# Probabilities turned by VectorE, a new order of the slots, and inverse roots on GpSimd in a local-attention kernel

## The chip, the cores and the metric

The kernel runs on one core of a Trainium2 chip. The metric is the device time of one execution in microseconds (us); lower is better. All data are 32-bit floats apart from masks and the first attention's split operands.

## What is computed

A batch of 8 sequences of 512 tokens with 128 channels goes through a layernorm. Its result feeds a causal attention with 16 heads of 8 channels, and a stack of 6 layers. The outputs of the two are added to the input. The stack takes nearly all the time, and the change is in it alone. One layer is, cut to what matters:

```python
x = shift_tokens(x)                       # half of the channels move by one token
q, k, v = split_heads(x @ Wqkv)           # 16 heads of 64
q = rotary(l2norm(q) * q_scale); k = rotary_inverse(l2norm(k) * k_scale)
# windows of 32 tokens: each looks at its own 32 keys and the 32 before
sim = masked(q @ k.T * 8)                 # key i-32 .. i only
out = softmax(sim) @ v
x = out @ Wo + x
y = layernorm(shift_tokens(x)) * g + b
x = (y @ W1a + b1a) * gelu(y @ W1g + b1g) @ W2 + b2 + x
```

## The kernel before, in words

The stack is the function `layers`. A unit is one pair of heads of one sequence in one layer: 6 x 8 x 8 = 384 units. The five engines each have a program written out by hand, and all run over the same slots (384 units and some to drain). In slot s an engine does one stage each of several units: the stage with lag L works on unit s - L. Engines meet only through semaphores. The 8 banks of PSUM (512 columns each) are named by `RAW_A, RAW_B, TURN, SCORE, Z_A, Z_B, OUT, FFN` (L577).

The stages of a unit are these.
- TensorE's `project` (L690) makes q and k of 512 tokens in the two RAW banks: four matmuls of 256 columns, each of which the trace shows as two.
- ScalarE squares them (L933), VectorE multiplies them by rotary tables into `rot_a` and `rot_b` (`multiply`, L1068) and sums the squares (`add_squares`, L1086). GpSimd adds the two rotary parts (`rotate`, L1255).
- The inverse norms come from `invert_norms` (L1094): VectorE does 11 small dependent steps on 128x32 numbers, once for two units, spread over a slot. The iterate is kept in the first columns of RAW_A. GpSimd then multiplies by the norms (`scale`, L1263).
- TensorE turns q and then k by transposes into the one bank TURN (`turn`, L708). ScalarE copies each out (L935 to L947); k is copied in two halves of 64 partitions, with zeros beside them, so that one score matmul serves both heads.
- `scores` (L733) adds to a mask in bank SCORE: 16 matmuls, each with 32 query columns as weights over all 128 partitions, and 128 moving columns. Every matmul of 32-bit floats shows as two, hence 32.
- VectorE takes the maxima and subtracts them (L1120, L1128), ScalarE does the exponential (L958), VectorE sums and inverts (L1137, L1145), GpSimd weighs (`weigh`, L1273).
- TensorE turns the probabilities (`turn_probs`, L748) back into bank SCORE and ScalarE copies them to `probs_t` (L919).
- The values are not projected: the probabilities weigh the rows of x itself, and the product of the value and output weights (`m_of`) is applied afterwards. For this TensorE turns windows of 64 keys of x (`turn_windows`, L722; ScalarE copies them, L949). `values` (L761) has 8 matmuls of 64 rows and 128 moving columns for four units' probabilities (a group of 4 pairs); ScalarE copies `z_t` (L964), and `project_out` (L776) applies `m_of` with 8 matmuls of 128 columns.

A sequence whose attention is done goes through its feed-forward part in 11 slots, one step in each; these steps lie between the stages in every engine's program (`ffn_first` and `ffn_second` on TensorE). Its inverse standard deviation takes 10 small steps of VectorE on 128x4 numbers (`invert_variance`, L1172), and GpSimd spreads the result (L1281).

The order in a slot before, on TensorE (L892):

```python
project(0), project(1), turn q, scores, values, turn k,
ffn_first, project_out, turn_windows, turn_probs, ffn_second
```

GpSimd's order (L1290) is rotate, weigh, spread_rows, scale. The weights of a layer are loaded by SyncE ahead of time.

Of the kernel before, what the change touches and what calls it, by code (L numbers as in the profile page):

```python
# [11 lines left out]
BF16 = mybir.dt.bfloat16  # L12
# [14 lines left out]
W = 32  # L27
# [482 lines left out]
def layers(nc, w_qkv, w_vt, q_scale, k_scale, w_o, w_1, w_2, columns, rotary, window_mask, state, ident, psum):  # L510
# [8 lines left out]
    TURN_LAG, SCORE_LAG, WEIGH_LAG, P_LAG, COPY_LAG, VALUE_LAG, OUT_LAG = 4, 5, 6, 7, 8, 11, 12  # L519
    KEYS_LAG, ADD_LAG, NORM_LAG, SCALE_LAG = 3, 1, 2, 3  # L520
# [4 lines left out]
    PAD = GK + W  # L525
    M_BATCH = 4
    STEPS = NEWTON + 1
    WQK_LOADS, M_LOADS, FFN_LOADS = 16 * 2, 16 * 2, 16 * (2 + len(FB))

    with ExitStack() as ctx:  # L530
# [16 lines left out]
        mask = sb("mask", [P, N], BF16)  # L547
# [9 lines left out]
        ntmp = sb("norm_tmp", [P, 32])  # L557
        q_t = sb("q_t", [P, 2, N])
        k_t = sb("k_t", [P, 2, 2, W + N])
# [4 lines left out]
        probs_t = sb("probs_t", [P, 2, NW, GROUP, W])  # L564
        windows = sb("windows", [P, 2, NW + 2, C])
        z_t = sb("z_t", [P, 2, 2, GROUP, P])
# [5 lines left out]
        ftmp = sb("rstd_tmp", [P, NT])  # L572
# [4 lines left out]
        RAW_A, RAW_B, TURN, SCORE, Z_A, Z_B, OUT, FFN = range(8)  # L577
# [11 lines left out]
        windows_turned, windows_ready = sem("windows_turned"), sem("windows_ready")  # L589
        scored, maxed, centred, exped = sem("scored"), sem("maxed"), sem("centred"), sem("exped")  # L590
        added_up, inverted, weighed = sem("added_up"), sem("inverted"), sem("weighed")
        p_turned, p_ready = sem("p_turned"), sem("p_ready")
# [4 lines left out]
        rstd_step, rows_ready, rows_turned = sem("rstd_step"), sem("rows_ready"), sem("rows_turned")  # L597
# [35 lines left out]
        def window_part(u):  # L633

            if u.pair == 0:
                return 0, 4, 2 * GK
            return 2 * u.pair + 2, 2, 2 * GK if u.pair < PAIRS - 1 else GK

# [8 lines left out]
        def _(sp):  # L647
            for dst, src in ((base[:], rotary), (sq[:, 0, :N], window_mask)):
                sp.dma_start(dst, src).then_inc(consts_loaded, 16)
# [37 lines left out]
        def _(pe):  # L687
            pe.wait_ge(consts_set, CONSTS)

            def project(u, half):  # L690
# [8 lines left out]
                if half == 0 and u.g % 2 and u.g >= 3:  # L699
                    pe.wait_ge(norm_step, STEPS * ((u.g - 1) // 2))  # L700
# [7 lines left out]
            def turn(u, j):  # L708
# [3 lines left out]
                if j == 0:  # L712
                    pe.wait_ge(scaled, u.g + 1)
                    pe.wait_ge(windows_ready, u.g + 1)
                else:
                    pe.wait_ge(q_ready, u.g + 1)
                src = rot_a[:, u.a_buf].rearrange("p (t a d) -> p t a d", t=NT, a=2)
                for t in range(NT):
                    last = pe.transpose(psum[:, TURN, t * P:(t + 1) * P], src[:, t, j, :], ident[:])  # L719
                last.then_inc((q_turned, k_turned)[j], 1)  # L720

            def turn_windows(u):  # L722

                if u is None:
                    return
                need(pe, k_ready, u.g)
                first, count, keys = window_part(u)
                for i in range(count):
                    w0 = W * (first + i)
                    last = pe.transpose(psum[:keys, TURN, i * P:(i + 1) * P], xs[:, u.n % 2, w0:w0 + keys], ident[:])  # L730
                last.then_inc(windows_turned, 1)

            def scores(u):  # L733
# [4 lines left out]
                need(pe, p_ready, u.g - 2)  # L738
                pe.matmul(psum[:, SCORE, :], identb[:], mask[:], start=True, stop=True)
                for t in range(NT):  # L740
                    for w in range(4):
                        q0 = t * P + w * W
                        last = pe.matmul(psum[W * w:W * w + W, SCORE, t * P:(t + 1) * P],  # L743
                                         q_t[:, u.two, q0:q0 + W], k_t[:, u.two, :, q0:q0 + GK],
                                         start=False, stop=True, skip_group_check=True)
                last.then_inc(scored, 1)

            def turn_probs(u):  # L748
# [3 lines left out]
                pe.wait_ge(weighed, u.g + 1)  # L752
                if u.g + 2 < TOTAL:
                    pe.wait_ge(centred, u.g + 3)
                else:
                    pe.wait_ge(p_ready, u.g)
                for t in range(NT):
# [651 lines left out]
```

## Time and profile before

| | us |
|---|---|
| median of 3 runs | 4243.76 (4228.45 to 4245.14) |
| the profiled execution's own time | 4244.28 |
| its span, first to last instruction | 4242.4 |
| granted clock of TensorE, mean | 0.97 of full speed |

In the profile each engine's busy time is a share of the span. TensorE has two rows, PE (matmuls) and PEld (weight loads, which run beside them). A matmul row's duration holds the time to fill and drain the array, so that neighbours overlap: the distance from one start to the next tells the cost, not the duration. The first 600 us or so are the layernorm and the causal attention. From 1000 to 4000 us the stack runs evenly, and readings are taken there. Waits of an engine are listed by what ended them.

### The profile page before, as it was taken

Reading aid. Unit: us, or ns where it says so; the run is one execution under the profiler, and the core shown is the slowest. Engines: PE = TensorE matmul, PEld = TensorE weight load, DVE = VectorE, ACT = ScalarE, POOL = GpSimd, SP = SyncE. Lnnn points to the kernel's source line nnn. Section 1 sums busy time; section 2 is a strip of 40 time slices with the busy share of each in tenths; the row PEclk is TensorE's granted clock in tenths of the full one; section 3 lists DMA queues with packets and bytes.
Section 4 is the critical chain, followed back from the end, with each engine's and each line's share of the span. In section 5 each row is a group of like instructions: output and inputs, shape, how many; then the busy total and the mean of one; then the engine's idle time right before and its main releaser. Section 6 shows DMA issues by size and latency. Waiting matters only on the chain. (4 is left out here: it accounts for less than half of the span.)

```text
span 4242.4 us, 100433 instructions
## 1 busy us (share of the span) xinstructions
PE 3844.9 (91%) x39104; PEld 3131.6 (74%) x39488; DVE 3137.8 (74%) x7181; ACT 2717.4 (64%) x4894; POOL 2073.3 (49%) x1217
## 2 busy tenths in 40 slices
PE   3778778999999999999999999999999999999997
PEld 2555546877787877778787777778787787778774
DVE  5655538877777878777787777787777777878772
ACT  0344446767677676767677676767767676776763
POOL 1000016655565655555565555655555555656550
PEclk7888889999999999999999999999999999999998
DMA  3222210000000000000000000000000000000000
GB/s 109 74 69 80 58 35 11 2 2 2 12 2 2 16 2 2 12 2 17 2 2 7 7 2 16 2 2 12 2 16 2 2 7 7 2 7 2 2 2 20
DMA packets 70627, 66.46 MB, mean 16 GB/s; under 512 B 5374, under 2 KB 65020, under 8 KB 70140
## 3 DMA queue, kind: packets, MB, share of 16 engines
q1 hardware_dynamic: 70156, 60.00, 5.1%
q8 instruction: 317, 5.19, 0.5%
q14 instruction: 154, 1.26, 0.1%
HBM read 38.76 MB, written 21.23 MB: 14 GB/s over the span
## 5 line engine op out<-in xcount | busy, mean ns | idle before, releaser
L1261 POOL TENSOR_TENSOR rot_a<-rot_a,rot_b 128x1024 f32<-128x1024 f32 x384 | 907.9, 2364 | 347.7 <-DVE rot_b L1082 347.4
L1278 POOL TENSOR_TENSOR probs<-probs,rden 128x512 f32<-128x512 f32 x384 | 401.1, 1044 | 1146.2 <-DVE rden L1150 1146.2
L1082 DVE TENSOR_TENSOR rot_a<-psum,rotary_table 128x512 f32<-128x512 f32 x768 | 525.7, 685 | 411.3 <-ACT sq L933 409.9
L703 PE MATMUL psum<-wqk,xs 128*128 128x256 f32 x3072 | 746.3, 386 | 83.7 <-ACT xs L917 61.8
L788 PEld LDWEIGHTS psum<-z_t,m_of 128*128 128x128 f32 x6144 | 734.4, 192 | 116.0 <-issue 114.4
L970 ACT COPY z_t<-psum 128x512 f32<-128x512 f32 x768 | 412.4, 589 | 624.7 <-PE psum L770 624.7
L788 PE MATMUL psum<-z_t,m_of 128*128 128x128 f32 x6144 | 749.6, 275 | 0.0
L703 PEld LDWEIGHTS psum<-wqk,xs 128*128 128x128 f32 x3072 | 570.0, 192 | 225.6 <-issue 87.8
L1270 POOL TENSOR_TENSOR rot_a<-rot_a,rnorm 128x1024 f32<-128x1024 f32 x384 | 731.5, 1905 | 0.0
L933 ACT ACTIVATE sq<-psum 128x512 f32<-128x512 f32 x768 | 449.9, 602 | 279.4 <-PE psum L703 279.0
L719 PE MATMUL psum<-ident,rot_a 128*128 128x128 f32 x3072 | 484.7, 280 | 47.1 <-ACT windows L955 46.4
L1082 DVE TENSOR_TENSOR rot_b<-psum,rotary_table 128x512 f32<-128x512 f32 x768 | 522.2, 680 | 0.0
L743 PE MATMUL psum<-k_t,q_t 128*32 128x128 f32 x12288 | 415.9, 276 | 60.9 <-issue 8.5
L1091 DVE TENSOR_REDUCE norm_sums<-sq 128x16 f32<-128x1024 f32 x384 | 465.0, 1211 | 0.7 <-DVE rnorm L1066 0.5
L719 PEld LDWEIGHTS psum<-ident,rot_a 128*128 128x128 f32 x3072 | 349.7, 141 | 145.4 <-issue 64.9
L770 PE MATMUL psum<-probs_t,windows 64*128 64x128 f32 x6144 | 446.7, 285 | 0.0
L770 PEld LDWEIGHTS psum<-probs_t,windows 64*128 64x128 f32 x6144 | 373.1, 187 | 77.1 <-issue 76.1
L743 PEld LDWEIGHTS psum<-k_t,q_t 128*32 128x32 f32 x12288 | 312.6, 110 | 118.7 <-issue 118.6
L281 PE MATMUL psum<-att_stacked 74*128 74x128 bf16 (+5 forms) x1792 | 283.3, 269 | 82.1 <-DVE att_top L454 68.4
L454 DVE TENSOR_REDUCE att_top<-psum 128x1 f32<-128x512 f32 (+3 forms) x512 | 216.8, 483 | 151.1 <-PE psum L281 150.5
L1250 POOL TENSOR_TENSOR rotary_table<-rotary_base,scales 128x512 f32<-128x512 f32 x12 | 15.1, 1280 | 552.9 <-DMA scales<-k_scale 552.9
L393 ACT ACTIVATE att_probs_t<-psum 128x512 f32<-128x512 f32 (+1 forms) x384 | 174.6, 532 | 170.7 <-PE psum L281 170.1
(130 smaller groups left out, 5883.4 us busy)
## 6 DMA issues: line engine op xcount, KB each, us to landing
att_scratch<-att_parts SPq DMA_DIRECT2D x48, 384.0 KB, 3.3
att_stacked<-att_scratch SPq DMA_DIRECT2D x32, 576.0 KB
wqk<-w_qkv SPq DMA_DIRECT2D x24, 256.0 KB, 3.3
wvt<-w_vt SPq DMA_DIRECT2D x6, 512.0 KB, 4.8
wo<-w_o SPq DMA_DIRECT2D x6, 512.0 KB, 5.9
out<-x_rows SPq DMA_DIRECT2D x8, 256.0 KB, 3.4
w<-w SPq DMA_DIRECT2D x6, 341.0 KB
w<-w SPq DMA_DIRECT2D x12, 64.0 KB
```

Source lines behind the costliest of these rows:

```text
L703: last = pe.matmul(psum[:, RAW_A + half, i * 2 * P:(i + 1) * 2 * P], xs[:, u.n % 2, PAD + t * P:PAD + (t + 1) * P], wqk[:, u.pair].rearran ...
L719: last = pe.transpose(psum[:, TURN, t * P:(t + 1) * P], src[:, t, j, :], ident[:])
L743: last = pe.matmul(psum[W * w:W * w + W, SCORE, t * P:(t + 1) * P], q_t[:, u.two, q0:q0 + W], k_t[:, u.two, :, q0:q0 + GK], start=False, s ...
L770: last = pe.matmul(psum[:, Z_A + h, w * P:(w + 1) * P], windows[rows, u.n % 2, 4 * u.member + w + 2 - 2 * h, :], probs_t[rows, u.group % 2 ...
L788: last = pe.matmul(psum[:, OUT, u.member * P:(u.member + 1) * P], m_of[:, u.layer % 2, h, GROUP * second + i, :], z_t[:, u.two, h, i, :], ...
L933: act.square(sq[:, u.two, half * N:(half + 1) * N], psum[:, RAW_A + half, :]).then_inc(squared[half], 1)
L970: last = act.copy(z_t[:, u.two, h].rearrange("p a (w q) -> p w a q", w=4), psum[:, Z_A + h, :].rearrange("p (w a q) -> p w a q", w=4, a=GR ...
L1082: last = dve.tensor_tensor(dst.rearrange("p (a h d) -> p a h d", a=4, h=2), raw_v, tab.unsqueeze(2).broadcast_to([P, 4, 2, DH]), ALU.mult)
L1091: dve.tensor_reduce(sums[:, (u.g // 2) % 2, 16 * u.two:16 * u.two + 16], sq[:, u.two, :].rearrange("p (a d) -> p a d", d=DH), AX.X, ALU.ad ...
L1261: pool.tensor_tensor(a, a, b[:, :, ::-1, :], ALU.add).then_inc(rotated, 1)
L1270: pool.tensor_tensor(a, a, rnorm[:, (u.g // 2) % 4, 16 * u.two:16 * u.two + 16].unsqueeze(2) .broadcast_to([P, 16, DH]), ALU.mult).then_in ...
L1278: pool.tensor_tensor(p, p, rden[:, u.two, :].unsqueeze(2).broadcast_to([P, 8, GK]), ALU.mult) \
```

## The change

It touches `layers` and the mask's shape.
- **Probabilities.** `turn_probs` leaves TensorE: VectorE transposes blocks of 32x32 from `probs` straight into `probs_t`. ScalarE's copy of them goes.
- **Scores.** They are made per head: 64 rows (one head's channels), 32 weight columns and 64 moving columns, in two banks of 256 columns. 32 matmuls (64 in the trace's count) take the place of 16; the mask comes as two matmuls of 256 columns. `k_t` no longer has zeros, and one copy of 128 partitions takes the place of two.
- **Values.** Four windows' keys lie in four groups of 32 partitions, and 8 matmuls of 32 rows and 256 moving columns (`own` is the window itself or the one before) write four banks. `turn_windows` becomes `turn_rows`: one transpose in each unit.
- **Banks.** Four banks (2 to 5) are shared: q and k in 2 and 3, the scores in 4 and 5; later in the slot the values in the first halves of all four. `take_shared` and new waits in `turn`, `scores` and `values` guard this.
- **Order of the slot on TensorE.** Scores, turn q, turn k, project, ffn_first, turn_rows, values, project_out, ffn_second. Value and output lags fall from 11 and 12 to 10 and 11.
- **Roots.** The norms' inverse roots move to GpSimd: 12 steps for two units, 6 in one slot and 6 in the next. The inverse standard deviation moves too: 11 steps for a sequence, in one slot.

```diff
-    TURN_LAG, SCORE_LAG, WEIGH_LAG, P_LAG, COPY_LAG, VALUE_LAG, OUT_LAG = 4, 5, 6, 7, 8, 11, 12
-    KEYS_LAG, ADD_LAG, NORM_LAG, SCALE_LAG = 3, 1, 2, 3
+    TURN_LAG, SCORE_LAG, WEIGH_LAG, VALUE_LAG, OUT_LAG = 4, 5, 6, 10, 11
+    KEYS_LAG, ADD_LAG, NORM_LAG, SCALE_LAG = 5, 1, 2, 3
...
             def turn(u, j):
...
                 if j == 0:
                     pe.wait_ge(scaled, u.g + 1)
-                    pe.wait_ge(windows_ready, u.g + 1)
-                else:
-                    pe.wait_ge(q_ready, u.g + 1)
+                    need(pe, z_ready, 2 * (u.g + TURN_LAG - VALUE_LAG))
+                    need(pe, rows_ready, u.g + TURN_LAG - KEYS_LAG)
...
+            def take_shared(s):
...
+                if s - TURN_LAG < TOTAL:
+                    pe.wait_ge(k_ready, s - TURN_LAG + 1)
...
             def scores(u):
...
                 pe.wait_ge(k_ready, u.g + 1)
-                need(pe, p_ready, u.g - 2)
+                need(pe, z_ready, 2 * (u.g + SCORE_LAG - VALUE_LAG) - 1)
...
                 for t in range(NT):
                     for w in range(4):
...
+                        for h in range(2):
+                            q0, rows = t * P + w * W, slice(DH * h, DH * h + DH)
+                            last = pe.matmul(psum[W * w:W * w + W, SCORE + h, t * GK:(t + 1) * GK],
+                                             q_t[rows, u.two, q0:q0 + W], k_t[rows, u.two, q0:q0 + GK],
+                                             start=False, stop=True, skip_group_check=True)
...
+            def values(u, s):
...
+                pe.wait_ge(p_turned, GROUP * (u.group + 1))
+                if s - SCORE_LAG < TOTAL:
+                    pe.wait_ge(centred, s - SCORE_LAG + 1)
+                for own in range(2):
+                    for w in range(4):
+                        rows = slice(W * w, W * w + W)
+                        last = pe.matmul(psum[:, SHARED + w, 0:N // 2], rows_of[rows, u.n % 2, u.member, own, :],
+                                         probs_t[rows, u.group % 2, 2 * u.member + own].rearrange("p a h q -> p (a h q)"),
+                                         start=own == 0, stop=own == 1)
...
             for s in range(SLOTS):
+                scores(unit_at(s, SCORE_LAG))
+                turn(unit_at(s, TURN_LAG), 0)
+                turn(unit_at(s, TURN_LAG), 1)
                 project(unit_at(s, 0), 0)
                 project(unit_at(s, 0), 1)
...
                 ffn_first(s)
+                take_shared(s)
+                turn_rows(unit_at(s, KEYS_LAG))
+                values(unit_at(s, VALUE_LAG), s)
                 project_out(unit_at(s, OUT_LAG))
...
             for s in range(SLOTS):
...
                 row_maxima(unit_at(s, SCORE_LAG))
...
                 centre(unit_at(s, SCORE_LAG))
...
+                turn_probs(unit_at(s, WEIGH_LAG))
+                add_squares(unit_at(s, ADD_LAG))
+                add_up(unit_at(s, SCORE_LAG))
+                invert_sums(unit_at(s, SCORE_LAG))
                 gate_hidden(batch_at(s, 8), 0)
                 gate_hidden(batch_at(s, 9), 2)
...
+                multiply(unit_at(s, 0), 0)
+                multiply(unit_at(s, 0), 1)
...
+            def norm_roots(u, first, count):
...
+                for i in range(first, first + count):
+                    if i == 0:
+                        pool.wait_ge(summed, 2 * k + 2)
+                    else:
+                        pool.wait_ge(norm_step, STEPS * k + i)
+                    root_step(i, rnorm[:, k % 4, :], sums[:, k % 2, :], ntmp[:, 0, :], ntmp[:, 1, :]).then_inc(norm_step, 1)
...
             for s in range(SLOTS):
                 rotate(unit_at(s, ADD_LAG))
-                weigh(unit_at(s, WEIGH_LAG))
-                spread_rows(batch_at(s, 4))
+                norm_roots(unit_at(s, NORM_LAG + 1), 6, STEPS - 6)
                 scale(unit_at(s, SCALE_LAG))
+                norm_roots(unit_at(s, NORM_LAG), 0, 6)
+                weigh(unit_at(s, SCORE_LAG))
+                variance_roots(batch_at(s, 3))
+                spread_rows(batch_at(s, 3))
```

The new functions that this calls are `turn_probs` on VectorE, one `dve.transpose` for a unit that waits on `weighed`, and `root_step` on GpSimd, whose 12 steps are each one `tensor_scalar` or `tensor_tensor` on 128x32 (norms) or, without the first, 128x4 (variances). Each waits on the semaphore of the one before.

## Rows read from the trace of the kernel before

**Rows 1.** The page's part 1: busy time, share of the span, instructions.
```profile
PE 3844.9 (91%) x39104; PEld 3131.6 (74%) x39488; DVE 3137.8 (74%) x7181; ACT 2717.4 (64%) x4894; POOL 2073.3 (49%) x1217
```

**Rows 2.** Busy time of every engine in the even stretch: window, its length, busy (instructions).
```profile
core 0: us, PE busy (x) PEld busy (x) DVE busy (x) ACT busy (x) POOL busy (x), PEclk, DMA share, GB/s
1000.00:4000.00 3000.00, 2857.57 (x29471) 2386.28 (x29788) 2361.97 (x5448) 2111.77 (x3753) 1739.15 (x1024) 1.00 0.02 6
```

**Rows 3.** Groups of instructions by line in that stretch, TensorE's turns that change.
```profile
L758 PE MATMUL psum<-ident,probs 128*128 128x128 f32 x1300 | 195.1, 273 | 0.0
...
L730 PE MATMUL psum<-ident,xs 128*128 128x128 f32 x730 | 139.2, 281 | 0.0
```

**Rows 4.** Who waited for whom in that stretch: us in total, times, longest.
```profile
POOL probs L1278 <- DVE rden L1150: 973.1, 325, 5.1
ACT z_t L970 <- PE psum L770: 526.4, 325, 1.7
...
PE psum L703 <- ACT xs L917: 53.9, 41, 1.3
...
PE psum L719 <- ACT windows L955: 39.5, 35, 1.1
```

**Rows 5.** Timeline of TensorE's matmuls over one slot: start us, us, instruction.
```profile
2004.41 1.89 PE L703 MATMUL psum<-wqk,xs 128*128 128x256 f32 x8
2006.14 0.60 PE L719 MATMUL psum<-ident,rot_a 128*128 128x128 f32 x4
2006.89 1.08 PE L743 MATMUL psum<-k_t,q_t 128*32 128x128 f32 x32
2007.90 1.16 PE L770 MATMUL psum<-probs_t,windows 64*128 64x128 f32 x16
2008.99 0.66 PE L719 MATMUL psum<-ident,rot_a 128*128 128x128 f32 x4
...
2010.34 1.95 PE L788 MATMUL psum<-z_t,m_of 128*128 128x128 f32 x16
2012.12 0.60 PE L730 MATMUL psum<-ident,xs 128*128 128x128 f32 x4
2012.56 0.60 PE L758 MATMUL psum<-ident,probs 128*128 128x128 f32 x4
2013.00 0.81 PE L703 MATMUL psum<-wqk,xs 128*128 128x256 f32 x3
```

**Rows 6.** Groups by line over the span: GpSimd's four operations, VectorE's largest sum.
```profile
L1261 POOL TENSOR_TENSOR rot_a<-rot_a,rot_b 128x1024 f32<-128x1024 f32 x384 | 907.9, 2364 | 347.7 <-DVE rot_b L1082 347.4
...
L1270 POOL TENSOR_TENSOR rot_a<-rot_a,rnorm 128x1024 f32<-128x1024 f32 x384 | 731.5, 1905 | 0.0
...
L1091 DVE TENSOR_REDUCE norm_sums<-sq 128x16 f32<-128x1024 f32 x384 | 465.0, 1211 | 0.7 <-DVE rnorm L1066 0.5
...
L1278 POOL TENSOR_TENSOR probs<-probs,rden 128x512 f32<-128x512 f32 x384 | 401.1, 1044 | 1146.2 <-DVE rden L1150 1146.2
...
L1286 POOL COPY rstd_rows<-rstd 128x512 f32<-128x512 f32 x48 | 29.4, 612 | 42.4 <-DVE rstd L1066 42.4
```

**Rows 7.** Timeline of all engines near that slot: VectorE, GpSimd and ScalarE instructions.
```profile
2004.56 0.20 DVE L1150 RECIPROCAL rden<-den 128x8 f32<-128x8 f32 x1
...
2004.84 1.04 POOL L1278 TENSOR_TENSOR probs<-probs,rden 128x512 f32<-128x512 f32 x1 [2.36 <-DVE rden L1150]
...
2008.51 0.68 DVE L1125 TENSOR_REDUCE score_max<-psum 128x8 f32<-128x512 f32 x1
...
2009.11 1.07 ACT L970 COPY z_t<-psum 128x512 f32<-128x512 f32 x2 [1.69 <-PE psum L770]
2009.22 0.69 DVE L1133 TENSOR_TENSOR probs<-psum,score_max 128x512 f32<-128x512 f32 x1
```

**Rows 8.** Busy time in 1000 to 4000 us of instructions on the norms' temporary.
```profile
1000.00:4000.00 3000.00, 271.32 (x1467) 1.00 0.02 6
```

**Rows 9.** The same for the variance's temporary.
```profile
1000.00:4000.00 3000.00, 57.18 (x369) 1.00 0.02 6
```

More of the change, by code:

```diff
@@ L546, in layers @@
         scales = sb("scales", [P, 2, DH])
-        mask = sb("mask", [P, N], BF16)
+        mask = sb("mask", [P, NT * GK], BF16)
         identb = sb("identb", [P, P], BF16)
@@ L737, in scores @@
                 pe.wait_ge(k_ready, u.g + 1)
-                need(pe, p_ready, u.g - 2)
-                pe.matmul(psum[:, SCORE, :], identb[:], mask[:], start=True, stop=True)
+                need(pe, z_ready, 2 * (u.g + SCORE_LAG - VALUE_LAG) - 1)
+                if u.g < VALUE_LAG:
+                    need(pe, centred, u.g)
+                for h in range(2):
+                    pe.matmul(psum[:, SCORE + h, :NT * GK], identb[:], mask[:], start=True, stop=True)
                 for t in range(NT):
@@ L741, in scores @@
                     for w in range(4):
[L742 to L745, printed above, removed]
+                        for h in range(2):
+                            q0, rows = t * P + w * W, slice(DH * h, DH * h + DH)
+                            last = pe.matmul(psum[W * w:W * w + W, SCORE + h, t * GK:(t + 1) * GK],
+                                             q_t[rows, u.two, q0:q0 + W], k_t[rows, u.two, q0:q0 + GK],
+                                             start=False, stop=True, skip_group_check=True)
@@ L746, in scores @@
                 last.then_inc(scored, 1)
-            def turn_probs(u):
+            def values(u, s):
                 if u is None:
                     return
[L752 to L757, printed above, removed]
-                    last = pe.transpose(psum[:, SCORE, t * P:(t + 1) * P], probs[:, u.four, t * P:(t + 1) * P], ident[:])
-                last.then_inc(p_turned, 1)
@@ L761, in values @@
-            def values(u):
-                if u is None:
-                    return
-                pe.wait_ge(p_ready, GROUP * (u.group + 1))
-                need(pe, z_ready, u.g)
-                for w in range(4):
-                    for h in range(2):
-                        rows = slice(DH * h, DH * h + DH)
-                        last = pe.matmul(psum[:, Z_A + h, w * P:(w + 1) * P],
-                                         windows[rows, u.n % 2, 4 * u.member + w + 2 - 2 * h, :],
-                                         probs_t[rows, u.group % 2, 4 * u.member + w].rearrange("p a q -> p (a q)"),
-                                         start=True, stop=True)
+                pe.wait_ge(p_turned, GROUP * (u.group + 1))
@@ L968, in copy_z @@
                 need(act, y_done, u.g - 1)
-                for h in range(2):
-                    last = act.copy(z_t[:, u.two, h].rearrange("p a (w q) -> p w a q", w=4),
-                                    psum[:, Z_A + h, :].rearrange("p (w a q) -> p w a q", w=4, a=GROUP))
-                last.then_inc(z_ready, 1)
+                for i in (2, 0):
+                    act.copy(z_t[:, u.two, :, i * W:(i + 2) * W].rearrange("p a (w q) -> p w a q", w=2),
+                                    psum[:, SHARED + i:SHARED + i + 2, 0:N // 2].rearrange("p w (a q) -> p w a q", q=W)) \
+                        .then_inc(z_ready, 1)
             def copy_m(layer, piece):
@@ L1143, in add_up, with turn_probs @@
                                   AX.X, ALU.add).then_inc(added_up, 1)
+            def turn_probs(u):
+                if u is None:
+                    return
+                dve.wait_ge(weighed, u.g + 1)
+                if u.member == 0:
+                    need(dve, zed, GROUP * (u.group - 1))
+                dve.transpose(probs_t[:, u.group % 2, :, u.member].rearrange("p b h q -> p h b q"),
+                              probs[:, u.four, :].rearrange("p (h b q) -> p h b q", h=2, q=W)).then_inc(p_turned, 1)
             def invert_sums(u):
```

246 lines of the change are left out of this document (101 added, 145 removed).

## The prediction

> **What bounds the kernel now.** I read the page's busy shares first: TensorE is busy for 91% of the span, VectorE 74%, ScalarE 64%, GpSimd 49% [rows 1]. A share over the whole span mixes the start with the layers, so next comes the even stretch from 1000 to 4000 us. There TensorE is busy for 2857.57 of 3000 us, GpSimd for 1739.15, and the granted clock is 1.00 [rows 2]. The probabilities are turned 1300 times there, four to a unit [rows 3]: 325 units, so one slot takes 3000 / 325 = 9.23 us. Of that TensorE is busy 8.79, VectorE 7.27, ScalarE 6.50 and GpSimd 5.35, and TensorE idles 0.44.
>
> The list of waits confirms who waits for whom. GpSimd waits 973.1 us for the inverted sums and ScalarE's z copies 526.4 us for TensorE; TensorE itself waits only 53.9 us for the shifted x and 39.5 us for the windows' copy, once in a sequence each [rows 4]. So TensorE's own work sets the slot, and the change is worth what it takes off TensorE, until another engine fills the slot. The timeline gives the price of each stage, from its start to the next one's [rows 5].
>
> **The change, part by part, for one slot.**
>
> *Turned probabilities leave TensorE.* From 2012.56 to 2013.00 us: 0.44 saved [rows 5]. VectorE's block transpose of 128x512 is in no row. The nearest is the subtraction of the same size, 0.69 us [rows 7]; I take that. As ends I take the shortest row, the reciprocal's 0.20, and the sum over twice the columns, 1.21 [rows 6]. It lies beside TensorE's work either way: VectorE gives up steps of 271.32 + 57.18 us in 325 units, 1.01 a slot [rows 8, 9], so it goes from 7.27 to 6.95 us, or 7.47 at the upper end. The values that need the transposes come four slots after the weighing.
>
> *Windows become rows.* 730 transposes in 325 units are 2.25 a slot [rows 3], at 0.11 each (four take 0.44 [rows 5]); one remains. Saved: 0.14.
>
> *Scores.* 32 matmuls now take from 2006.89 to 2007.90, 1.01 us, while 16 of project_out, full height and the same 128 columns, take from 2010.34 to 2012.12, 1.78 us or 0.111 each [rows 5]. So four tiles of 32 weight columns run side by side, and what is paid is a set: 8 sets at 0.126 us. After the change there are 64 matmuls, in 8 sets of eight tiles, with half the columns. Ends: 0.50 us if a set costs its columns, and 2.02 us if each matmul costs what one costs now (1.01 / 32 = 31.6 ns). I take 1.01, the same number of sets at the same price, as the values' sets of only two tiles also cost about 0.11 to 0.14. The mask keeps its 512 columns: nothing.
>
> *Values.* Now 1.09 us [rows 5], 8 sets of two tiles: 8 x 0.111 = 0.89, and 0.20 for the change of tile shape. After: 16 matmuls of 256 columns, 4 sets of four. A full-height pass of 256 columns costs (2006.14 - 2004.41) / 8 = 0.216 [rows 5], so 4 x 0.216 + 0.20 = 1.06. Ends: 0.86 without the 0.20, and 1.93 if only two tiles run together, as the 64-row tiles do now. Saved: 0.03.
>
> *New order.* The two waits on ScalarE, (53.9 + 39.5) / 325 = 0.29 a slot, get cover: project now follows the scores and both turns, and the rows' copy is made under project_out. The added waits are these. (a) The scores wait for the first half of z's copies, turn q for the second and for the rows. Everything on TensorE queues behind. The copies take 1.07 us [rows 7] and project_out's 1.78 stands before the scores: covered, uncovered they would cost under 1.3 us. (b) The values wait for the subtraction of this slot's maxima. That is 0.71 + 0.69 us from the start of the maxima [rows 7], under two turns and project (0.87 + 1.73 us): nothing, as long as VectorE is free when the scores end; 1.4 us a slot if that cover goes. (c) VectorE's transpose waits for GpSimd's weighing of the slot before, and behind it stand the sums, the inversion and the multiplications, on which the next slot's project waits. (d) GpSimd's roots wait for the squares' sums, with the weighing behind them. No weight load is moved; only the mask's single load shrinks.
>
> *Roots on GpSimd.* No row has a small step there. Two shapes fit one line: 512 columns take 1.044 us, 1024 take 1.905 [rows 6], so 1.68 ns a column and 0.18 us fixed; the copy of 512 columns at 0.612 has the same fixed part with 0.84 ns a column. A step of 32 columns is then an estimated 0.21 to 0.24 us, and a wait adds about 0.08: the weighing starts at 2004.84, the reciprocal ended at 2004.76 [rows 7]. I take 0.30; the ends are 0.21 without a wait, and 0.69, the whole 512-column copy with one. GpSimd's slot becomes 2.36 + 1.91 + 1.04 + 0.61 / 8 = 5.39 [rows 6], plus 12 x 0.30 / 2 = 1.80, plus 11 x 0.27 / 8 = 0.37: 7.56 us. It is hidden, but with the least room of all. The one slot of eight that holds the variance needs 5.31 + 1.80 + 11 x 0.27 + 0.61 = 10.7 us of GpSimd, some 2.2 over a slot of 8.5. Its results are due a slot later, so I let half of that be felt: 1.2 us for each sequence, 0.15 a slot, as TensorE waits for `scale` or VectorE for `weighed`.
>
> **Sum.** 0.44 + 0.14 + 0.03 = 0.61 of TensorE's work, 0.29 of waits, less 0.15: 0.75 us a slot, 8.48 us left. Times 384 units: 288 us. The profiled execution's own time is 4244.28 us, within 0.02% of the median, so 4244 - 288 = **3956 us**. Filling and draining lose one slot of 408, which I leave out.
>
> **A rule that speaks against the change.** [rows 5] show 32 matmuls started in 1.01 us, 31.6 ns apart on average; the stretch has no denser one. The Trainium skill, page "TensorE: Matmul & The Clock Gate", section "Wait — 56ns, not 53.3ns?", says that starts never come closer than about 25 ns, however few the columns. By that the 64 score matmuls take an estimated 1.60 us, 0.59 more than I booked, and the sum would be 3956 + 227 = 4183 us; no row here reaches that density, so the trace neither bears it out nor refutes it.
>
> **Rivals.**
> - *Scores at half price* (0.50). For: sets already cost about one pass whatever the number of tiles. Against: a set of eight also has eight weight loads. It gives 0.51 more, but the slot then nears GpSimd's 7.56, so I count 0.42: 3795 us. Chance 0.13.
> - *Scores between*: the closeness of starts limits them, but less sharply, half way from 1.01 to 2.02. That is 1.51 us, 0.50 more, 3956 + 192 = 4148 us. Chance 0.12. The page's floor would belong here.
> - *Scores paid per matmul*, the other side: each of 64 costs 31.6 ns, 2.02 us, 1.01 more than booked. 3956 + 388 = 4344 us, slower. It decides from (1.01 + 0.75) / 64 = 27.5 ns a matmul. For: no denser stretch exists in the trace. Against: a set of four now costs 0.126 and a single matmul 0.111, so three more starts cost next to nothing. Chance 0.09.
> - *GpSimd becomes the bound.* With a step of p us its slot is 5.35 + 7.4 p: over 8.48 from p = 0.42, over 9.23 from p = 0.53. At 0.48 that is 8.90 us a slot, about 4120 us; at 0.6, 9.79 us and 4459 us, slower. For: each of the 12 steps waits for the one before. Against: two shapes agree on 0.18 fixed. Chance 0.05 for 0.42 to 0.53, 0.06 above.
> - *The values' tiles run only in pairs* (1.93 us, 0.87 more than booked): 4290 us if nothing else gives; with a stall of 0.15 gone, near no change. Chance 0.05.
>
> **Numbers.** The forecast has 0.50, and its own range is 3830 to 4070 (stalls from none to 0.4 a slot, values from 0.86 to 1.2). What a measurement of this kernel can tell from no change is about 0.5%, 21 us. Faster: 0.50 + 0.13 + 0.12 + 0.05 = 0.80. Same: 0.05, the pairs. Slower: 0.09 + 0.06 = 0.15. The range from 3760 to 4240 takes in the half-price scores and the cases between, and leaves out the slower ones and the pairs.
>
> **What would show it.** In the changed profile: slots of about 8.5 us (units in a stretch); TensorE still the busiest, near 95%, granted clock 1.00; the distance from the scores' start to the turn's near 1.0 us (2.0 or 0.5 decides the scores' rivals), the values' near 1.06; GpSimd's small steps 0.3 us apart and its busy share near 85%; VectorE's transpose 0.69 us. Wrong would be: TensorE idle for over 1 us a slot with `rot_a` from GpSimd as releaser, or the values waiting each slot for VectorE's `probs`.

## The result, and the profile after

The changed kernel takes a median of **3988.56 us** over 4 runs (3986.29 to 3990.57). The kernel before takes 4239.39 us over 4 runs (4228.45 to 4245.14). The ratio is 0.941, with a 95% interval from 0.939 to 0.943. So 251 us are saved where 288 were forecast, and the time lies 33 us above the predicted 3956 us, inside its own range. The profiled execution took 3987.73 us, with a span of 3985.5 us.

Part 1 of the page of after, the counterpart of [rows 1]:

```profile
PE 3656.4 (92%) x50144; PEld 2810.7 (71%) x50144; DVE 2997.3 (75%) x4973; ACT 2197.4 (55%) x4126; POOL 2734.5 (69%) x4049
```

TensorE's share hardly moved, and GpSimd's rose from 49% to 69%. As before, the reading is taken from the even part. The busy time of each engine from 1000 to 3800 us of after (window, its length, busy time and instructions, granted clock, DMA share, GB/s):

```profile
1000.00:3800.00 2800.00, 2716.24 (x38977) 2126.11 (x38976) 2258.78 (x3590) 1683.65 (x3121) 2307.41 (x3433) 0.99 0.02 7
```

VectorE's transpose (L1098) ran 326 times in it, once in each unit, so a slot takes 2800 / 326 = 8.59 us (forecast 8.48, before 9.23). TensorE is busy for 8.33 of it (8.79 before) and idles 0.26 (0.44 before); VectorE is busy 6.93 (forecast 6.95) and GpSimd 7.08 (the forecast 7.56 also counts the waits between its small steps). The slot shrank by 0.46 + 0.18 = 0.64 us, and 0.64 x 384 units is 246 us.

This split by busy and idle time is not one by work and waiting. The mask's matmul has no row in before: all that TensorE shows there on the mask is its weight load (count, shortest, median and longest ns, first and last start):

```profile
L739 PEld LDWEIGHTS psum<-mask,identb x384: 95/98/152, 648.4 to 4151.2; 128*128 128x128 bf16 x192
```

In [rows 5] 0.75 us pass from the start of q's turn to the scores. That is the 0.44 of a turn and the 0.31 that the mask takes in the timeline below, but 0.15 of it, from 2006.74 to 2006.89, stands as idle. So 0.15 of the 0.44 us idle before was the mask's work, which after shows as busy. The waits that the lists name fell only from 0.29 to 0.26 us a slot, as shown below.

Timeline of TensorE's matmuls in after, one slot and the start of the next:

```profile
2007.88 0.38 PE L745 MATMUL psum<-mask,identb 128*128 128x256 bf16 x2
2008.19 0.86 PE L750 MATMUL psum<-k_t,q_t 64*32 64x64 f32 x64
2008.98 1.09 PE L714 MATMUL psum<-ident,rot_a 128*128 128x128 f32 x8
2009.91 1.89 PE L697 MATMUL psum<-wqk,xs 128*128 128x256 f32 x8
2011.63 0.27 PE L733 MATMUL psum<-ident,xs 128*128 128x128 f32 x1
2011.84 1.15 PE L765 MATMUL psum<-probs_t,rows_of 32*128 32x256 f32 x16
2012.91 2.05 PE L782 MATMUL psum<-z_t,m_of 128*128 128x128 f32 x16
2014.80 0.60 PE L828 MATMUL psum<-ident,rstd_rows 128*128 128x128 f32 x4
...
2015.55 0.86 PE L750 MATMUL psum<-k_t,q_t 64*32 64x64 f32 x64
2018.38 0.44 PE L714 MATMUL psum<-ident,rot_a 128*128 128x128 f32 x2 [1.97 <-POOL rot_a L1200]
```

From one start to the next, against [rows 5]: the scores take 0.79 us instead of 1.01, the values about 1.08 (1.07 in this slot) instead of 1.09, the one transpose of rows 0.20 to 0.21, and project_out 1.89 instead of 1.78. The turns of the probabilities, 0.44, are gone. The last line is the new wait: the turn of q waits 1.97 us for GpSimd's `scale` (L1200).

The only wait of PE in the list of after from 1000 to 3800 us (total us, times, longest), the counterpart of [rows 4]:

```profile
PE psum L714 <- POOL rot_a L1200: 83.8, 44, 2.1
```

TensorE's waits for the shifted x and for the windows' copy are gone. In their place stands one of 83.8 us in 44 pieces, 83.8 / 326 = 0.26 us a slot, about one of 2 us for each sequence. GpSimd's timeline over the same stretch shows where it comes from:

```profile
2005.38 0.29 POOL L1206 TENSOR_SCALAR norm_sums<-norm_sums 128x32 f32<-128x32 f32 x1 [2.83 <-DVE norm_sums L1061]
...
2007.23 1.04 POOL L1251 TENSOR_TENSOR probs<-probs,rden 128x512 f32<-128x512 f32 x1
2008.35 0.20 POOL L1208 TENSOR_SCALAR rstd<-var 128x4 int32<-128x4 int32 x1
...
2011.19 0.20 POOL L1221 TENSOR_TENSOR rstd<-rstd,rstd_tmp 128x4 f32<-128x4 f32 x1
2011.46 0.61 POOL L1259 COPY rstd_rows<-rstd 128x512 f32<-128x512 f32 x1
2012.03 2.37 POOL L1191 TENSOR_TENSOR rot_a<-rot_a,rot_b 128x1024 f32<-128x1024 f32 x1
2014.35 0.24 POOL L1210 TENSOR_TENSOR norm_tmp<-rnorm 128x32 f32<-128x32 f32 x1
...
2016.42 1.90 POOL L1200 TENSOR_TENSOR rot_a<-rot_a,rnorm 128x1024 f32<-128x1024 f32 x1
```

The variance's 11 steps and the spread hold GpSimd from 2008.35 to 2012.03, 3.7 us in a row. The next `rotate`, six norm steps and `scale` queue behind; `scale` ends at 2018.32, and TensorE's turn starts at 2018.38.

### The profile page after: what moved, and what is told of

Read it like the earlier page. It is cut to its first block and busy times, and to the rows that moved or that the text cites. A ratio compares the mean times of both kernels' runs of the same rounds, so it can differ in the third digit from the quotient of the medians.

```text
span 3985.5 us, 120994 instructions
## 1 busy us (share of the span) xinstructions
PE 3656.4 (92%) x50144; PEld 2810.7 (71%) x50144; DVE 2997.3 (75%) x4973; ACT 2197.4 (55%) x4126; POOL 2734.5 (69%) x4049
## 5 line engine op out<-in xcount | busy, mean ns | idle before, releaser
L782 PEld LDWEIGHTS psum<-z_t,m_of 128*128 128x128 f32 x6144 | 714.8, 191 | 127.6 <-issue 127.6
L782 PE MATMUL psum<-z_t,m_of 128*128 128x128 f32 x6144 | 787.7, 281 | 0.0
L1200 POOL TENSOR_TENSOR rot_a<-rot_a,rnorm 128x1024 f32<-128x1024 f32 x384 | 730.4, 1902 | 27.8 <-POOL rnorm L1221 0.4
L926 ACT COPY q_t<-psum 128x512 f32<-128x512 f32 x384 | 224.0, 583 | 849.6 <-PE psum L714 849.6
L697 PEld LDWEIGHTS psum<-wqk,xs 128*128 128x128 f32 x3072 | 575.1, 198 | 83.8 <-issue 13.5
L714 PE MATMUL psum<-ident,rot_a 128*128 128x128 f32 x3072 | 433.6, 286 | 116.7 <-POOL rot_a L1200 116.7
L1069 DVE TENSOR_REDUCE score_max<-psum 128x8 f32<-128x512 f32 x384 | 265.4, 691 | 319.7 <-PE psum L750 318.5
L1061 DVE TENSOR_REDUCE norm_sums<-sq 128x16 f32<-128x1024 f32 x384 | 451.7, 1176 | 0.0
L714 PEld LDWEIGHTS psum<-ident,rot_a 128*128 128x128 f32 x3072 | 339.4, 144 | 155.9 <-POOL rot_a L1200 126.2
L765 PE MATMUL psum<-probs_t,rows_of 32*128 32x256 f32 x6144 | 440.0, 400 | 0.5 <-DVE probs L1078 0.5
L765 PEld LDWEIGHTS psum<-probs_t,rows_of 32*128 32x128 f32 x6144 | 277.5, 184 | 161.0 <-issue 150.8
L750 PE MATMUL psum<-k_t,q_t 64*32 64x64 f32 x24576 | 329.7, 224 | 0.0
```

Source lines behind the costliest of these rows:

```text
L697: last = pe.matmul(psum[:, RAW_A + half, i * 2 * P:(i + 1) * 2 * P], xs[:, u.n % 2, PAD + t * P:PAD + (t + 1) * P], wqk[:, u.pair].rearran ...
L714: last = pe.transpose(psum[:, (Q_BANK, K_BANK)[j], t * P:(t + 1) * P], src[:, t, j, :], ident[:])
L750: last = pe.matmul(psum[W * w:W * w + W, SCORE + h, t * GK:(t + 1) * GK], q_t[rows, u.two, q0:q0 + W], k_t[rows, u.two, q0:q0 + GK], start ...
L765: last = pe.matmul(psum[:, SHARED + w, 0:N // 2], rows_of[rows, u.n % 2, u.member, own, :], probs_t[rows, u.group % 2, 2 * u.member + own] ...
L782: last = pe.matmul(psum[:, OUT, u.member * P:(u.member + 1) * P], m_of[:, u.layer % 2, h, GROUP * second + i, :], z_t[:, u.two, 2 * i + h, :],
L1061: dve.tensor_reduce(sums[:, (u.g // 2) % 2, 16 * u.two:16 * u.two + 16], sq[:, u.two, :].rearrange("p (a d) -> p a d", d=DH), AX.X, ALU.ad ...
```

## The experiments

**The theory** after this reading: TensorE's work sets the slot; the new order hides the other engines' work; what was not gained is the variance on GpSimd, a burst once a sequence. **The rivals:** a saved piece of TensorE's work only turns into waiting; VectorE's added transposes cost time; the norms' steps on GpSimd, not the variance's, are what costs or pays; the tile order makes the scores cheap; the order is worth little. Each run below is the changed kernel with the edit shown. Where no range stands beside a time, it is that of a single execution. On the chips of these runs the kernel before took 4239 to 4241 us, so that totals compare within the 0.5% of the prediction.

### The variance off GpSimd

```diff
 # VectorE's slot
                 copy_variance(batch_at(s + 1, 3))
+                variance_roots(batch_at(s + 1, 3))
 # GpSimd's slot
-                variance_roots(batch_at(s, 3))
```

> The 11 small steps of the inverse standard deviation go back to VectorE, at the end of the slot, right behind the copy of the variance; GpSimd keeps the norms' roots and the spreading. Theory (GpSimd's one overlong slot for each sequence makes TensorE wait for the scaled q and k): GpSimd's slot with the variance falls from about 10.7 to 7.6 us, TensorE's waits for rot_a (83.8 us in 326 slots) all but vanish, and 384 / 326 x 84 = 99 us are gained: 3890 us (3870 to 3915). Rival (the wait only moves: VectorE's 11 steps of about 0.2 us delay the maxima and through them the values, or GpSimd's order, not its load, is what makes TensorE wait): 3960 us or more, with a new wait for VectorE in its place.

Measured: 3923.27 us (3907.8 to 3925.75), ratio to before 0.925 (0.922 to 0.928). That is 65 us off the changed kernel, and a little above the range expected. Two of its waits from 1000 to 3800 us:

```profile
PE psum L765 <- DVE probs L1078: 45.6, 42, 1.4
...
PE psum L714 <- POOL rot_a L1231: 4.9, 4, 1.2
```

The wait for `rot_a` fell from 83.8 to 4.9 us, so the burst was its cause. A new one came: the values wait 1.1 us per sequence for VectorE's subtraction, as the 11 steps now stand ahead of the maxima there. So the steps were spread:

```diff
 # VectorE's slot
                 centre(unit_at(s, SCORE_LAG))
+                variance_roots(batch_at(s, 3), 3, 2)
                 turn_probs(unit_at(s, WEIGH_LAG))
+                variance_roots(batch_at(s, 3), 5, 2)
                 add_squares(unit_at(s, ADD_LAG))
+                variance_roots(batch_at(s, 3), 7, 2)
                 add_up(unit_at(s, SCORE_LAG))
+                variance_roots(batch_at(s, 3), 9, 2)
...
                 copy_variance(batch_at(s + 1, 3))
+                variance_roots(batch_at(s + 1, 3), 0, 3)
 # GpSimd's slot
-                variance_roots(batch_at(s, 3))
```

> As in the first experiment the variance's 11 steps go to VectorE, but only three stand at the end of the slot, and the other eight in pairs between the operations of the next: behind the subtraction, the transposes, the squares' sums and the sums of the probabilities. Theory (in the first experiment the chain of 11 steps delayed the maxima once for each sequence, and the values waited for the subtraction): that wait (45.6 us in 333 slots) goes too, 0.15 us a slot, 56 us: about 3868 us (3850 to 3890). Rival (VectorE is too full in the slots after it, and another wait comes in): 3910 us or more.

Measured: 3884.6 us (3876.87 to 3904.92), ratio 0.918 (0.914 to 0.922). The busy time from 1000 to 3800 us:

```profile
1000.00:3800.00 2800.00, 2773.43 (x40229) 2167.82 (x40214) 2404.47 (x4149) 1720.90 (x3209) 2272.08 (x3059) 1.00 0.03 7
```

and two of its waits in the same stretch:

```profile
PE psum L714 <- POOL rot_a L1236: 23.8, 46, 1.2
...
PE psum L765 <- DVE probs L1078: 0.8, 3, 0.5
```

With 338 units in the stretch a slot is 8.28 us, 0.31 shorter than after. The wait for `rot_a` gives 0.19 of that (0.26 to 23.8 / 338 = 0.07); TensorE idles only 0.08 a slot. The granted clock is back at 1.00 (0.99 in after), which is worth about 0.09: 1% of 2800 us in 326 units, an estimate as the view has two digits.

### Are the norms' steps on GpSimd worth something?

All 12 go back to VectorE, in ones and twos between its large operations:

```diff
 # VectorE's slot; odd and even are the units of a pair
                 centre(unit_at(s, SCORE_LAG))
+                norm_roots(odd, 6, 2)
                 turn_probs(unit_at(s, WEIGH_LAG))
+                norm_roots(odd, 8, 2)
                 add_squares(unit_at(s, ADD_LAG))
+                norm_roots(odd, 10, 2)
                 add_up(unit_at(s, SCORE_LAG))
+                norm_roots(even, 0, 1)
...
 # GpSimd's slot
-                norm_roots(unit_at(s, NORM_LAG + 1), 6, STEPS - 6)
-                norm_roots(unit_at(s, NORM_LAG), 0, 6)
```

> The 12 steps of the norms' roots go back to VectorE, spread between its operations; the variance's steps stay on GpSimd. Theory (the roots had to leave VectorE: it is busy 6.93 of 8.59 us, and 12 dependent steps of 0.2 us for two units add 1.2): GpSimd's waits vanish, but VectorE has only about 0.3 us left in a slot, and the maxima, the subtraction and the multiplications come late: no gain, 3970 to 4100 us, with TensorE waiting for VectorE. Rival (GpSimd's load is the only thing in the way): 3890 to 3920 us.

Measured: 4025.07 us, 36 more. The busy time from 1000 to 3800 us:

```profile
1000.00:3800.00 2800.00, 2701.44 (x38936) 2105.19 (x38935) 2653.43 (x5537) 1660.31 (x3116) 1842.33 (x1477) 1.00 0.02 7
```

VectorE is now busy for 95% of the stretch, GpSimd for 66%, and TensorE still waits 62.0 us for `rot_a`. So the norms' move to GpSimd keeps VectorE, which took over the turns, from filling the slot. In this even stretch that buys nothing: both kernels do 326 units in it, 8.59 us a slot. The 36 us lie elsewhere, 13 of them ahead of the first scores (at 653.9 instead of 640.6 us). The norms' move is a small gain at most, and the variance's move, in one burst as it was made, is a loss of about 100 us (3988.6 - 3884.6).

### Is the work taken off TensorE what counts?

Four transposes of a constant go into unused columns ahead of the values, as much work as the turned probabilities were. They change no output.

```diff
+                for t in range(NT):
+                    pe.transpose(psum[:, SCORE + t // 2, N // 2 + (t % 2) * P:N // 2 + (t % 2 + 1) * P], mean_w[:], ident[:])
                 for own in range(2):
```

> TensorE does four transposes of a constant more for each unit, into unused columns of two banks, ahead of the values: the work that the turned probabilities took before, with no new wait for data. Theory (TensorE's own work sets the slot): 4 x 0.11 = 0.44 us more a slot, x 384 = 169 us: about 4157 us (4130 to 4185). Rival (the slot is set by GpSimd or by a chain of waits, and TensorE has room): under 60 us more, below 4050 us.

Measured: 4069.93 us, 81 more, about half of the 0.44 x 384 = 169 that the work alone makes. TensorE's timeline in one slot of it:

```profile
2002.42 0.27 PE L733 MATMUL psum<-ident,xs 128*128 128x128 f32 x1
2002.53 0.60 PE L763 MATMUL psum<-ident,mean_w 128*128 128x128 f32 x4
2003.06 1.15 PE L767 MATMUL psum<-probs_t,rows_of 32*128 32x256 f32 x16
```

and one line of its waits, 1000 to 3800 us:

```profile
PE psum L714 <- POOL rot_a L1202: 44.2, 43, 1.2
```

From the rows' transpose to the values 0.64 us pass instead of 0.20, exactly the 0.44. But a longer slot gives GpSimd more time for its burst: its wait falls from 0.26 to 44.2 / 317 = 0.14 us a slot, and the granted clock is 1.00. So in the changed kernel 0.44 us of TensorE's work is worth 0.21 us a slot (81 / 384); neither "all of it" nor "none" was right.

### VectorE's transpose done twice

```diff
+                dve.transpose(probs_u[:].rearrange("p (b h q) -> p h b q", h=2, q=W),
+                              probs[:, u.four, :].rearrange("p (h b q) -> p h b q", h=2, q=W))
```

> VectorE transposes the probabilities twice, the first time into a scratch tile that nobody reads: 0.63 us more of VectorE in each slot. Theory (VectorE's transposes lie beside TensorE's work; VectorE idles about 1.6 us of 8.6): under 40 us more, 3990 to 4030 us. Rival (VectorE's chain from the maxima to the multiplications sets when the next slot can go on): 0.63 x 384 = 242 us more, about 4230 us. In between would mean that the room is used up in the slots without feed-forward work.

Measured: 3999.21 us, 11 more for 0.7 us of VectorE's work a slot, which is under the 0.5%. The transposes are hidden, as the prediction had it.

### The scores' order of tiles

```diff
-                    for w in range(4):
-                        for h in range(2):
+                    for h in range(2):
+                        for w in range(4):
```

> The 32 score matmuls of a unit in another order: in each block of 128 queries first the four tiles of one head, then the four of the other, in place of head by head within each window. Theory (the stage is paid by how fast instructions come, as its second half with starts 12 to 13 ns apart suggests; order within a set of eight does not matter): the stage stays at 0.79 us, 3970 to 4010 us. Rival (what counts is that eight different tiles stand next to one another): sets of four at 0.11 us or more give about 1.0 us, 0.2 x 384 = 80 us more, about 4070 us.

Measured: 3985.84 us, and the stage is 0.79 us as before the edit. In which of these two orders the tiles of a set come does not matter. In both, eight different tiles stand next to one another, so an order that repeats a tile is not tested.

### The order of the slot

Project goes ahead of the scores, in TensorE's program alone:

```diff
+                project(unit_at(s, 0), 0)
+                project(unit_at(s, 0), 1)
                 scores(unit_at(s, SCORE_LAG))
                 turn(unit_at(s, TURN_LAG), 0)
                 turn(unit_at(s, TURN_LAG), 1)
-                project(unit_at(s, 0), 0)
-                project(unit_at(s, 0), 1)
```

> Only the order of TensorE's slot: project stands first again, then the scores and both turns, and the rest as it is. Theory (the new order is needed to cover the subtraction of the maxima): between the scores' end and the values stand two turns and one row, 0.93 + 0.20 us, in place of 2.86; the maxima and the subtraction need about 1.5 us, so TensorE waits some 0.4 us or more in each slot without feed-forward work in between: 4070 to 4250 us. Rival (order does not matter, since VectorE and ScalarE have slack): within 30 us of the changed kernel, 3960 to 4020 us.

Measured: 4235.94 us, 247 more, nearly the whole gain. The waits are others than expected, though (1000 to 3800 us):

```profile
PEld psum L733 <- ACT k_t L928: 208.7, 256, 1.0
PEld psum L697 <- DVE rot_b L1051: 182.3, 391, 0.9
...
PE psum L733 <- ACT k_t L928: 75.7, 104, 0.7
```

TensorE waits for ScalarE's copies of the turned q and k and for VectorE's multiplications, and not for the subtraction. ScalarE's and VectorE's own orders stayed, and project came too early for them. The number fitted with the wrong mechanism, so two more runs took it apart. The first turns q and k behind project:

```diff
                 scores(unit_at(s, SCORE_LAG))
-                turn(unit_at(s, TURN_LAG), 0)
-                turn(unit_at(s, TURN_LAG), 1)
                 project(unit_at(s, 0), 0)
                 project(unit_at(s, 0), 1)
+                turn(unit_at(s, TURN_LAG), 0)
+                turn(unit_at(s, TURN_LAG), 1)
```

> TensorE's slot is scores, project, turn q, turn k, and the rest as it is; only TensorE's order moves. The scores keep their head start for the subtraction of the maxima (project stands between), but the turns lose project as cover for ScalarE's copies of q and k. Theory (what the new order covers is the two copies, 1.2 us after the turns, and not the subtraction): in slots with no feed-forward step behind the turns TensorE waits about 0.9 us for the copy of k, and ScalarE's squares, which stand behind those copies in its program, come late too: 4100 to 4230 us. Rival (it is the subtraction that needed cover): as the changed kernel, 3970 to 4020 us.

Measured: 4046.86 us, 58 more. Its largest wait from 1000 to 3800 us:

```profile
PEld psum L733 <- ACT k_t L928: 221.2, 271, 1.0
```

The copies of q and k lose project as their cover and become a wait, but it costs less than expected. The second puts project first again and lets ScalarE (squares ahead of the copies) and VectorE (multiplications ahead of the maxima) follow:

```diff
 # TensorE as in the run with project first; ScalarE:
+                square(unit_at(s, 0), 0)
+                square(unit_at(s, 0), 1)
...
 # VectorE:
+                multiply(unit_at(s, 0), 0)
+                multiply(unit_at(s, 0), 1)
                 row_maxima(unit_at(s, SCORE_LAG))
```

> Project first, then scores and turns, as in the fourth experiment, but here the other engines' programs follow: ScalarE squares before it copies the turned q and k and does the exponential, VectorE multiplies before the maxima. This is the fair test of the order. Theory (the order itself is worth something: with the turns next to the values the copies of q and k stay uncovered in the slots without a feed-forward step behind the turns, three of eight, at 0.9 us): 0.33 us a slot, 130 us: about 4115 us (4060 to 4160). Rival (the fourth experiment was slow only because ScalarE's and VectorE's programs did not fit it): 3970 to 4020 us.

Measured: 4349.5 us, 361 more than the changed kernel, above what either side expected, and slower than the kernel before (4241.32 us beside it). TensorE's timeline in one slot:

```profile
2001.48 0.86 PE L750 MATMUL psum<-k_t,q_t 64*32 64x64 f32 x64
2002.27 1.09 PE L714 MATMUL psum<-ident,rot_a 128*128 128x128 f32 x8
2004.09 0.33 PE L733 MATMUL psum<-ident,xs 128*128 128x128 f32 x1 [0.73 <-ACT k_t L928]
2005.09 1.15 PE L765 MATMUL psum<-probs_t,rows_of 32*128 32x256 f32 x16 [0.67 <-DVE probs L1078]
```

and one line of its waits from 1000 to 3800 us:

```profile
PE psum L765 <- DVE probs L1078: 205.1, 257, 1.8
```

Both waits stand there, for the copies of q and k and for the subtraction. The copies have lost project as their cover, as in the two runs before. The subtraction is late for another reason, as VectorE's timeline of the same slot shows:

```profile
2003.54 0.68 DVE L1069 TENSOR_REDUCE score_max<-psum 128x8 f32<-128x512 f32 x1
```

The scores end at 2002.34, but VectorE, whose multiplications now come first, starts the maxima 1.2 us later. With project first on TensorE alone, where the maxima come first on VectorE, the subtraction was not among TensorE's waits. From the turns to the rows 1.82 us pass instead of 0.93, and from the rows to the values 1.00 instead of 0.20: 1.69 us in this slot. The slot's mean is 2800 / 294 = 9.52 us, 0.93 above after, since not all slots wait for both and the wait for `rot_a` is gone. So the changed kernel's work in this order, with these orders on ScalarE and VectorE, loses the whole gain and more. Whether the new order alone would have helped the old work was not tried.

### A version that beats both

The spread variance, and the rows' transpose behind the values:

```diff
 # with the spread variance of above; TensorE:
-                turn_rows(unit_at(s, KEYS_LAG))
                 values(unit_at(s, VALUE_LAG), s)
+                turn_rows(unit_at(s, KEYS_LAG))
 # ScalarE, copy_z:
+                act.wait_ge(rows_turned, min(u.g + VALUE_LAG - KEYS_LAG + 1, TOTAL))
```

> As the kernel with the spread steps, and the transpose of the rows stands behind the values, ahead of project_out. Theory (a change of tile shape costs about 0.1 us each way, on the instruction before it: the rows' transpose takes 0.20 where a transpose takes 0.11, and project_out 1.89 where it took 1.78): the values then follow project, so the one 0.09 stays, and project_out gains 0.1 at most because the rows stand between: 0 to 35 us less than the kernel with the spread steps. Rival (ScalarE's copy of z now waits for the rows as well and the scores of the next slot come later): slower than that kernel by 10 us or more.

Measured: 3878.82 us (3867.47 to 3879.59), ratio 0.914 (0.912 to 0.917): 110 us less than the changed kernel. Against the spread variance alone the intervals overlap, so this edit's own part is not settled. TensorE's timeline in one slot:

```profile
1999.62 1.02 PE L855 MATMUL psum<-work,w 128*128 128x512 f32 x2
2000.57 1.15 PE L765 MATMUL psum<-probs_t,rows_of 32*128 32x256 f32 x16
2001.65 0.33 PE L733 MATMUL psum<-ident,xs 128*128 128x128 f32 x1
2001.82 1.95 PE L782 MATMUL psum<-z_t,m_of 128*128 128x128 f32 x16
2003.60 1.02 PE L855 MATMUL psum<-work,w 128*128 128x512 f32 x2
2004.46 0.38 PE L745 MATMUL psum<-mask,identb 128*128 128x256 bf16 x2
```

Project_out, no longer beside the values' 32-row tiles, is back at 1.78 us, and the rows' transpose takes 0.17. The stage that now stands ahead of the values pays instead: the feed-forward step of L855 takes 0.95 us there and 0.86 behind project_out, so that little is won.

## Why the prediction was right

**What bounds.** Right: TensorE stayed the busiest at 97% of the even part, and adding to VectorE cost 11 us.

**TensorE's work.** The sum was right by luck: three of its terms are off and cancel.

| | booked | measured |
|---|---|---|
| turned probabilities | -0.44 | -0.44 |
| windows become rows | -0.14 | -0.05 |
| scores | 0 | -0.22 |
| values | -0.03 | -0.01 |
| project_out | 0 | +0.11 |
| sum, us a slot | -0.61 | -0.61 |

- *Scores.* I took the set's price unchanged, 8 x 0.126. Measured is 0.79 us, 8 x 0.099: between that and the half-price rival's 0.50. Both slower rivals fall, paid per matmul and the one half way. 64 matmuls in 0.79 us are 12.3 ns apart on average. The Trainium skill's floor of about 25 ns between starts (page "TensorE: Matmul & The Clock Gate", section "Wait — 56ns, not 53.3ns?") does not hold here, where neighbours use different tiles of the array; for one tile no run here tests it. The prediction held that the trace of before neither bears the floor out nor refutes it, because it read only the average of 31.6 ns. That was a misreading. Here are TensorE's score matmuls in before in the first 0.04 us of the stage in [rows 5] (window, its length, busy time and count, granted clock, DMA share, GB/s):

```profile
2006.88:2006.92 0.04, 0.03 (x4) 1.00 0.00 0
```

Four starts lie within 0.04 us, under 14 ns apart on average. So the kernel before already showed tiles side by side starting closer than the floor allows, which spoke against both slower rivals.
- *Rows and project_out.* The step that failed is "8 x 0.111 = 0.89, and 0.20 for the change of tile shape", which put the whole change of tile shape into the values. The values did come out at the booked 1.06 (1.08). But the stages beside the 32-row tiles pay too: the transpose ahead takes 0.20 instead of 0.11 and project_out behind 1.89 instead of 1.78. With other turns between, the same transpose takes 0.11 again; with the transpose between, project_out takes 1.78.

**Waits.** Booked: 0.29 gone, 0.15 new, a gain of 0.14. The 0.29 did go: neither of the two waits is left in the list. The new one has the place and the releaser that the text names, `rot_a` once a sequence, but "I let half of that be felt: 1.2 us" was too small: it measures 2.0 us. The next slot's six norm steps stand between, and nothing gives the time back before TensorE needs `scale`. Behind some of these waits the granted clock falls (below), for an estimated 0.09 more. Waits and clock together leave 0.03 (0.64 - 0.61) where 0.14 was forecast; that is the missing 0.11 us a slot (0.75 - 0.64). The single figures do not quite add up to it: 0.29 - 0.26 - 0.09 is -0.06, and where the 0.09 between the two lies is open, and the 0.61 is read from single slots. The spread variance shows what is left without it: 3884.6 us, near the 4244 - 0.90 x 384 = 3898 us that the prediction's terms give with no stall.

**GpSimd as the bound.** The rival fell. These are two of its small steps and VectorE's transpose, by line, of after from 1000 to 3800 us (busy us, mean ns, idle before):

```profile
L1098 DVE STREAM_TRANSPOSE probs_t<-probs 128x512 f32<-128x512 f32 x326 | 228.9, 702 | 62.9 <-POOL probs L1251 62.9
...
L1212 POOL TENSOR_TENSOR norm_tmp<-norm_tmp,norm_sums 128x32 f32<-128x32 f32 x326 | 82.2, 252 | 25.6
...
L1212 POOL TENSOR_TENSOR rstd_tmp<-rstd_tmp,var 128x4 f32<-128x4 f32 x82 | 16.4, 200 | 6.4
```

The estimate from two large shapes held, if a little low: steps of 32 columns take 0.22 to 0.29 us where 0.21 to 0.24 was worked out, and their starts lie 0.29 to 0.38 us apart, where 0.30 was taken; for 4 columns it is 0.28 where 0.27 was taken. The transpose takes 0.70 us where I took 0.69. It does wait for the weighing, 62.9 us in the stretch, and nobody waits for it in turn.

**The covers.** Wait (b), for the subtraction, costs nothing in the given order, as booked: it is not among TensorE's waits of after. The 1.4 us that I gave as its price without that cover was not seen: with project first on TensorE alone it is not among the waits either, and with project first on all engines it measures 205.1 / 257 = 0.80 us each time, with VectorE's multiplications ahead of the maxima as a part of the cause. The copies of q and k, which had no line in the prediction, lie under the same project, and show as waits in all three runs that move it or the turns.

## What to carry to other kernels

Before work is moved to an engine with room on average, add up the one slot in which its longest burst falls, with all that queues behind the burst up to the consumer: here 69% busy was no protection against 3.7 us in a row, and the same steps spread over another engine won 104 us more. Work put back on the bounding engine cost only half of itself here, as that burst's wait shrank with it. When stages are reordered, look for what covers each copy, and at what each other engine does first: here two orders with project first cost 247 and 361 us, where the change gained 251.

## What was not expected of the hardware

**Half the clock behind a wait.** In after, TensorE's granted clock from 1000 to 3800 us is 0.99; with the variance spread it is 1.00. Its matmuls around one of the waits:

```profile
1255.13 1.89 PE L697 MATMUL psum<-wqk,xs 128*128 128x256 f32 x8
...
1263.60 1.94 PE L714 MATMUL psum<-ident,rot_a 128*128 128x128 f32 x8 [1.97 <-POOL rot_a L1200]
1265.34 2.76 PE L697 MATMUL psum<-wqk,xs 128*128 128x256 f32 x8
1267.93 0.27 PE L733 MATMUL psum<-ident,xs 128*128 128x128 f32 x1
```

and the granted clock (third from the end) in windows around this wait and behind the one of the same 1.97 us at 2016:

```profile
1255.00:1262.00 7.00, 6.64 (x114) 5.45 (x112) 6.62 (x12) 4.94 (x10) 5.95 (x15) 1.00 0.00 0
...
1265.00:1267.00 2.00, 2.00 (x7) 1.69 (x6) 1.54 (x3) 1.53 (x3) 2.00 (x2) 0.50 0.00 0
...
2018.50:2022.00 3.50, 3.50 (x31) 3.01 (x33) 2.61 (x5) 2.90 (x6) 3.50 (x3) 1.00 0.00 0
```

Behind the first wait the clock is at 0.50, the 1.2 GHz level: the turns take 1.74 us instead of 0.93 and project 2.59 instead of 1.73, 1.67 us lost on top of the wait. Behind the second, equally long, it stays at 1.00, the 2.4 GHz level. What tells the two apart is open. In the run with the constant's transposes, whose waits are at most 1.2 us, the stretch's clock is 1.00.

**Tiles side by side start closer than expected, at about 12 ns on average, and cost their neighbours.** Each stage next to 32-row tiles was 0.09 to 0.11 us longer. That changing the tiling mode drains the engine is what the Trainium skill says (page "TensorEngine Tiling (Array Packing)", section "Key Properties"); it gives no time, and the trace agrees as far as a cost shows.
